# Who builds which table: row tables to VectorE, three pieces to GpSimd, two direct steps, and ScalarE's spreads in three portions

## The chip, the cores and the metric

One Trainium2 chip, all 8 cores. The same program runs on each; a core has all rows of the image and an eighth of its columns. The time is that of the slowest core, in microseconds of the device, as the median of several runs.

## The reference

Two layers work on x of shape (1, 16, 2048, 2048), channels M = 16. Each layer mixes the 16 channels of every pixel (t, s) with a matrix of its own for that pixel, which is a sum of a part that depends on the row and a part that depends on the column:

```
ret = einsum('BGMTS,GMN->BGNTS', x, w + I)
hq = einsum('BGMTS,BTGIM->BGITS', x, qw1);  ret += einsum('BGITS,BTGIM->BGMTS', hq, qw2)
hk = einsum('BGMTS,BSGIM->BGITS', x, kw1);  ret += einsum('BGITS,BSGIM->BGMTS', hk, kw2)
ret += x * qdd[t] + x * kdd[s]
```

So y = x (W + I + Q_t + K_s), where Q_t is diag(qdd) plus two outer products of qw1 and qw2 of row t, and K_s the same of column s. Layer 1 takes the result of layer 0. All is float32.

## The kernel before

A core's columns are 128 strips of two; a tile is 64 strips (128 columns) by half of the rows. There are four tiles: lane set 0 with blocks 0 and 1, then lane set 1 with blocks 1 and 0. In the partition dimension lie the channels together with interleaved row positions; a 64 by 64 matrix on half of the array applies the 16 by 16 matrix to four rows ("lanes") at once.

Each tile goes through four phases: k0 and q0 (layer 0, by columns and by rows), then q1 and k1. A phase is 32 groups of four matrices (UNITS), in 8 steps of four groups (STEP = 16 matrices). The list `rounds` (line 70) gives the order for PE, VectorE and ScalarE alike: tile 0's k0 alone; then for each tile 35 rounds in which q0 and, three rounds later, q1 run side by side; then rounds in which k1 of the tile and, one round later, k0 of the next run side by side. A group is 16 matmuls into one of 7 PSUM banks. VectorE adds the results of q0 and k1 to what is there (L514), ScalarE copies those of k0 and q1 (L543).

PE reads its matrices from a ring of two steps for each of two streams, "own" (k0, q0) and "swap" (q1, k1). A step is spread from a table into the ring (16 by 16 entries widened with zeros to four lanes): VectorE does it in one instruction (L483) for all of own and every other step of swap, ScalarE in four (L530), one for each lane, for the rest. The spread of the step after next is issued at the first group of each step (`next_spreads`), so the one of the next tile's k0 step 0 is issued by VectorE at group 28 of q0, and that of k1 at group 28 of q1.

Tables are built by `make` (lines 266 to 306) from factors that SP loads: multiply the outer products (L287), the diagonal (L294), add the two products (L297), for rows add the base matrix (L301), and the last sum (L306). An item is one step of 16 matrices:
- "first": a step of tile 0's first k table, built straight into its place. `DIRECT = 4`: steps 0 to 3, of which VectorE builds 0, 2 and 3, GpSimd 1.
- "piece": a quarter-size form of a whole column table, of which there are four (layer, block). VectorE builds it, SP writes it to DRAM (`save`, L372) and reads it back widened over lanes and positions (`load_columns`, L379) into k_table.
- "rows": one step of a q table for one layer, written to q_table. GpSimd builds them all, 16 for lane set 0 and then 16 for lane set 1, in the order of steps, layer 0 ahead of layer 1.

VectorE's makes stand by hand in its stream: item 0, the spread of step 0, item 1, the spread of step 1, item 2, and then `MAKES` says after which group of tile 0's k0 the others come. GpSimd works through its list as the factors come (three buffers; VectorE has four).

SP issues all transfers but one in one order by hand (lines 387 to 433): factor loads, the 16 chunks of tile 0's x (a chunk is four strips, two groups), the saves of the four pieces, and the first column tables. Then a loop over tiles: the k1 table where a new one is due, GpSimd's factor loads with x chunks of the next tile between them (six chunks fit beside the present tile), the next tile's k0 table, and then store by store, with an x load behind each from the third on, as chunks of the tile leave. `row_items` says which of GpSimd's factor loads come ahead of the stores and which between them. VectorE's factors, its diagonal, two piece buffers and the identity lie in the last four chunks of the second x region (`EARLY_CHUNKS`), and x loads of tile 1 into these wait until they are free.

## Time and profile before

| | us |
|---|---|
| median of 3 runs | 433.95 (433.19 to 434.54) |
| profiled execution | 428.93 |
| its span, slowest core (0) | 427.1 |
| spans of the other cores | 416.7 to 426.6 |
| PE busy in it | 320.8 |
| VectorE busy | 290.9 |
| ScalarE busy | 216.5 |
| GpSimd busy | 126.0 |

The span runs from the first to the last instruction of the slowest core; the execution's own time is 1.8 us longer. Busy shares are means over stages that differ: rows below that come from a stretch give its bounds in us from the start of the span. L numbers are lines of the kernel before. "outer", "inner" are the two x buffers, "prod" the PSUM banks. An engine's row in a timeline is start, duration, engine, line, operation, what it writes and reads, and in brackets how long the engine was idle before it and what ended that.

### The profile page before, as it was taken

How to read it: one execution, taken by the hardware profiler on the slowest of the kernel's cores; microseconds unless marked ns; L12 is line 12 of the kernel's file. 1: busy time of each engine (PE TensorE's matmuls, PEld its weight loads, DVE VectorE, ACT ScalarE, POOL GpSimd, SP SyncE). 2: the span in 40 equal slices, each digit the busy share in tenths (PEclk: the TensorE clock that was granted, in tenths of full speed). 3: DMA queues.
4: the chain of work that ended last, by engine and by line, in shares of the span. 5: the costliest groups of instructions: out<-in, count | busy, mean ns of one | idle time of the engine just before them, and what ended most of it. 6: DMA issues, size and time to landing. Idle time of an engine off the chain costs nothing.

```text
span 427.1 us, 18250 instructions; the slowest of 8 cores (416.7 to 427.1 us)
## 1 busy us (share of the span) xinstructions
PE 320.8 (75%) x8248; PEld 300.8 (70%) x8248; DVE 290.9 (68%) x386; ACT 216.5 (51%) x386; POOL 126.0 (30%) x170
## 2 busy tenths in 40 slices
PE   7575789767975877987946669399956796989990
PEld 7565688656874776977845568398845685879990
DVE  4726449647864749696965469478975775987880
ACT  1233467455744534676843437367844544774420
POOL 2533778994000000999154367000000000000000
PEclk9989999898989869899999999989998998999997
DMA  7999995381599978554799997700699992003998
GB/s 152 251 244 263 293 320 143 121 243 61 128 285 306 308 215 236 147 159 130 188 309 312 300 334 231 228 5 3 156 288 313 301 270 66 4 3 85 250 249 209
DMA packets 84700, 86.58 MB, mean 203 GB/s; under 512 B 12560, under 2 KB 79120, under 8 KB 84624
## 3 DMA queue, kind: packets, MB, share of 16 engines
q1 hardware_dynamic: 83584, 85.14, 70.3%
q8 instruction: 65, 1.06, 1.0%
q10 hardware_dynamic: 1040, 0.29, 0.3%
q14 instruction: 11, 0.09, 0.1%
HBM read 50.81 MB, written 34.60 MB: 200 GB/s over the span
## 4 chain that ended last, share of the span: by engine, by line
PE 41%; DMA 19%; issue 13%; DVE 10%; SPq 7%; POOL 7%; ACT 1%; POOLq 0%; DVEq 0%
PE prod L587 41%; DMA outer<-x_tiles 9%; DMA pool_factors<-q_factors 5%; DVE ring_own L483 3%; SPq L363 3%; DVE inner L514 2%; POOL pool_factors L287 2%; DVE outer L514 2%; DMA out_tiles<-outer 2%; POOL q_table L301 2%; SPq L351 2%; POOL q_table L306 1%; DMA columns<-outer 1%; DMA outer<-k_factors 1%; POOL q_table L294 1%
## 5 line engine op out<-in xcount | busy, mean ns | idle before, releaser
L587 PE MATMUL prod<-outer,ring_own 64*64 64x128 f32 x4096 | 268.9, 284 | 53.8 <-issue 22.5
L587 PE MATMUL prod<-inner,ring_swap 64*64 64x128 f32 x4096 | 264.4, 283 | 40.4 <-DMA outer<-x_tiles 27.6
L587 PEld LDWEIGHTS prod<-outer,ring_own 64*64 64x64 f32 x4096 | 246.0, 139 | 64.6 <-issue 38.3
L587 PEld LDWEIGHTS prod<-inner,ring_swap 64*64 64x64 f32 x4096 | 244.8, 138 | 49.3 <-issue 34.5
L543 ACT ACTIVATE inner<-prod 128x512 f32<-128x512 f32 x128 | 75.4, 599 | 111.5 <-PE prod L587 111.3
L514 DVE TENSOR_TENSOR outer<-prod,outer 128x512 f32<-128x512 f32 x128 | 85.9, 688 | 60.2 <-PE prod L587 59.7
L514 DVE TENSOR_TENSOR inner<-prod,inner 128x512 f32<-128x512 f32 x128 | 83.8, 686 | 29.4 <-PE prod L587 28.5
L543 ACT ACTIVATE outer<-prod 128x512 f32<-128x512 f32 x128 | 73.6, 601 | 59.1 <-PE prod L587 58.9
L287 POOL TENSOR_TENSOR pool_factors<-pool_factors 128x512 f32<-128x512 f32 x33 | 35.1, 1063 | 133.2 <-DMA pool_factors<-q_factors 123.6
L483 DVE TENSOR_TENSOR ring_own<-k_table,mask 128x1024 f32<-128x1024 f32 x32 | 38.8, 1212 | 13.3 <-DMA k_table<-columns 7.4
L483 DVE TENSOR_TENSOR ring_own<-q_table,mask 128x1024 f32<-128x1024 f32 x32 | 38.8, 1212 | 9.7 <-POOL q_table L306 7.9
L530 ACT ACTIVATE ring_swap<-k_table,same_e 128x256 f32<-128x256 f32 x64 | 36.5, 726 | 14.5 <-PE prod L587 14.5
L530 ACT ACTIVATE ring_swap<-q_table,same_e 128x256 f32<-128x256 f32 x64 | 37.5, 754 | 8.6 <-POOL q_table L306 4.3
L297 POOL TENSOR_TENSOR pool_factors<-pool_factors 128x256 f32<-128x256 f32 x33 | 25.6, 776 | 0.0
L301 POOL TENSOR_TENSOR q_table<-q_table,base_sb 128x256 f32<-128x256 f32 x32 | 24.1, 754 | 0.0
L306 POOL TENSOR_TENSOR q_table<-pool_factors,q_table 128x256 f32<-128x256 f32 x32 | 22.3, 697 | 4.6
L294 POOL TENSOR_TENSOR q_table<-same_m,pool_factors 128x256 f32<-128x256 f32 x32 | 21.1, 659 | 0.0
L483 DVE TENSOR_TENSOR ring_swap<-q_table,mask 128x1024 f32<-128x1024 f32 x16 | 19.4, 1212 | 1.1 <-POOL q_table L306 1.0
L483 DVE TENSOR_TENSOR ring_swap<-k_table,mask 128x1024 f32<-128x1024 f32 x16 | 19.4, 1211 | 0.0
L287 DVE TENSOR_TENSOR outer<-outer 128x512 f32<-128x512 f32 x7 | 5.1, 724 | 7.7 <-DMA outer<-k_factors 7.7
L562 PE MATMUL prod<-outer 128*128 128x128 f32 x56 | 7.9, 312 | 1.5 <-POOL outer L464 1.5
L562 PEld LDWEIGHTS prod<-outer 128*128 128x128 f32 x56 | 7.7, 227 | 1.5 <-POOL outer L464 1.5
(22 smaller groups left out, 18.5 us busy)
## 6 DMA issues: line engine op xcount, KB each, us to landing
outer<-x_tiles SPq DMA_DIRECT2D x64, 512.0 KB, 7.8
out_tiles<-outer SPq DMA_DIRECT2D x128, 256.0 KB, 5.8
pool_factors<-q_factors SPq DMA_DIRECT2D x32, 280.0 KB, 6.9
k_table<-columns SPq DMA_DIRECT2D x11, 512.0 KB, 9.1
columns<-outer SPq DMA_DIRECT2D x8, 128.0 KB, 6.3
outer<-k_factors SPq DMA_DIRECT2D x6, 140.0 KB, 6.6
outer<-k_factors SPq DMA_DIRECT2D x3, 280.0 KB, 9.5
outer<-k_factors ACTq DMA_DIRECT2D x1, 280.0 KB, 4.9
```

What stands on the lines that cost most here:

```text
L287: eng.tensor_tensor(second, second, first, ALU.mult).then_inc(multiplied_out[b], 1)
L294: eng.tensor_tensor(diag, same[:, :].rearrange("p (o n) -> p o n", o=1).broadcast_to([P, STEP, M]), of_diag, ALU.mult).then_inc(multiplied ...
L297: eng.tensor_tensor(rest, second[:, :, 0, :], second[:, :, 1, :], ALU.add).then_inc(summed[b], 1)
L301: eng.tensor_tensor(diag, diag, base_sb[:, layer, :].rearrange("p (o n) -> p o n", o=1).broadcast_to([P, STEP, M]), ALU.add).then_inc(summ ...
L306: eng.tensor_tensor(entries, rest, diag, ALU.add).then_inc(built[b], 1)
L363: sp.dma_start(there[h * HALF:(h + 1) * HALF], outer[half * HALF:(half + 1) * HALF, first:first + CHUNK_PAIRS, :, :].rearrange("p a t w -> ...
L483: dve.tensor_tensor(*spread_all(stream, at, mask)).then_inc(filled[stream]["dve"], 1)
L514: dve.tensor_tensor(there, products(*group), there, ALU.add).then_inc(dve_evac, 1)
L530: last = act.activation(ring[stream][:, at % RINGS, :, :, e], table_of(*streams[stream][at]), ACT.Copy, scale=same_e[:, e:e + 1])
L543: act.activation(tile_of(*group), products(*group), ACT.Copy).then_inc(act_evac, 1)
L562: pe.matmul(prod[:, j % BANKS, 0, :], ident, ident, start=True, stop=True)
L587: last = pe.matmul(prod[there * HALF:(there + 1) * HALF, bank(*group), j, :], ring[stream][rows, at % RINGS, one - first_matrix(tile, ph, ...
```

## The change

- `DIRECT` is 2: VectorE builds step 0 directly and GpSimd step 1; steps 2 and 3 of tile 0's first k0 come from DRAM, in a load of half the size of a table's half.
- VectorE's items are "first" 0, the piece of layer 0, block 0, and the row tables of steps 0 and 3 of lane set 0 in both layers (four). They are made after groups 4, 8, 12 and 16 of tile 0's k0.
- GpSimd's items are "first" 1, the other twelve row tables of lane set 0, the three other pieces, and the sixteen row tables of lane set 1.
- A piece is built in k_table's part for layer 1 (its first half), with no diagonal buffer of VectorE's; the first load of layer 1's table waits for all saves.
- SP's order is new: the two "first" loads go, saves 1 to 3 and tile 0's k1 table come after the x loads of tile 1 that fit, and tile 1's k0 table after them. Of lane set 1's factor loads three come between the stores of tile 0, eight ahead of those of tile 1 and five between them (before: none, eight, eight).
- ScalarE issues a spread in three portions, lane 0 at the first group of a step, lanes 1 and 2 at the second, lane 3 at the third. The first portion carries the waits and the last the signal.
- `EARLY_CHUNKS` is 3.

```diff
--- before.py
+++ after.py
@@ -39,9 +39,10 @@
 RINGS = 2
 FIRSTS = RANK + 1
 DEPTHS = {"dve": 4, "pool": 3}
-DIRECT = 4
-MAKES = {4: 3, 12: 4, 16: 5, 20: 6}
-EARLY_CHUNKS = 4
+DIRECT = 2
+SHARES = {0: ((0,),), 1: ((1, 2),), 2: ((3,),)}
+MAKES = {4: 2, 8: 3, 12: 4, 16: 5}
+EARLY_CHUNKS = 3
 WARMUPS = 28
 Q_LAG = 3
 K_LAG = 1
@@ -111,11 +112,15 @@
     def first_matrix(tile, ph, s):
         return SIDE - STEP * (s + 1) if backwards(tile, ph) else STEP * s
 
+    pieces = [(0, 0), (1, 0), (0, 1), (1, 1)]
+    by_vector = (0, 3)
     items = {
-        "dve": [("first", 0), ("piece", (0, 0)), ("first", 2), ("first", 3)] + [
-            ("piece", (layer, bl)) for layer, bl in ((1, 0), (0, 1), (1, 1))],
-        "pool": [("first", 1)] + [("rows", (s, layer, r)) for s in range(LANE_SETS) for r in range(STEPS)
-                                  for layer in range(LAYERS)],
+        "dve": [("first", 0), ("piece", (0, 0))] + [
+            ("rows", (0, layer, r)) for r in by_vector for layer in range(LAYERS)],
+        "pool": [("first", 1)] + [
+            ("rows", (0, layer, r)) for r in range(STEPS) if r not in by_vector for layer in range(LAYERS)] + [
+            ("piece", piece) for piece in pieces[1:]] + [
+            ("rows", (s, layer, r)) for s in range(1, LANE_SETS) for r in range(STEPS) for layer in range(LAYERS)],
     }
 
     with ExitStack() as ctx:
@@ -139,16 +144,14 @@
         pool_factors = sb("pool_factors", [P, DEPTHS["pool"], STEP, FACTORS])
 
         early = outer[:, 2 * PAIRS - SHARED_PAIRS - EARLY_CHUNKS * CHUNK_PAIRS:, :, :].rearrange("p a t w -> p (a t w)")
-        sizes = {"factors": DEPTHS["dve"] * STEP * FACTORS, "diag": STEP * M, "pieces": 2 * STEP * M, "ident": P}
+        sizes = {"factors": DEPTHS["dve"] * STEP * FACTORS, "ident": P}
         starts = dict(zip(sizes, [sum(list(sizes.values())[:i]) for i in range(len(sizes))]))
 
         def early_part(name):
             return early[:, starts[name]:starts[name] + sizes[name]]
 
         ident = early_part("ident")
-        pieces = early_part("pieces").rearrange("p (i r n) -> p i r n", i=2, r=STEP)
         factors = {"dve": early_part("factors").rearrange("p (i r f) -> p i r f", i=DEPTHS["dve"], r=STEP), "pool": pool_factors}
-        dve_diag = early_part("diag").rearrange("p (r n) -> p r n", r=STEP)
         columns = nc.dram_tensor("columns", [LAYERS, BLOCKS, HALVES, M, SIDE * M], F32).ap()
 
         prod = ctx.enter_context(nc.psum_tensor("prod", [P, BANKS, UNITS, P], F32))
@@ -192,12 +195,14 @@
             for at in last.values():
                 eng.wait_ge(*filled_by(stream, at))
 
-        def piece_at(i):
-
-            return sum(kind == "piece" for kind, _ in items["dve"][:i])
-
-        def built_by(b, kind, what):
+        def built_by(kind, what):
+            b = next(b for b in items if (kind, what) in items[b])
             return built[b], items[b].index((kind, what)) + 1
+
+        def piece_place(piece):
+
+            first = pieces.index(piece) * STEP
+            return k_table[:, 1, first:first + STEP, :]
 
         def base_of(tile):
 
@@ -234,13 +239,12 @@
 
         def table_wait(eng, tile, ph, s):
             if ph[0] == "q":
-                eng.wait_ge(*built_by("pool", "rows", (TILES[tile][0], LAYER[ph], s)))
+                eng.wait_ge(*built_by("rows", (TILES[tile][0], LAYER[ph], s)))
             elif (tile, ph) == (0, "k0") and s < DIRECT:
-                eng.wait_ge(*built_by("pool" if s == 1 else "dve", "first", s))
+                eng.wait_ge(*built_by("first", s))
             else:
                 part = first_matrix(tile, ph, s) * 2 // SIDE
-                direct = (LAYER[ph], part) == (0, 0)
-                eng.wait_ge(k_loaded[LAYER[ph]][part], (k_loads(tile) - direct) * 16)
+                eng.wait_ge(k_loaded[LAYER[ph]][part], k_loads(tile) * 16)
 
         def table_of(tile, ph, s):
             first = first_matrix(tile, ph, s)
@@ -274,19 +278,17 @@
             if kind == "first":
                 entries = k_table[:, 0, what * STEP:(what + 1) * STEP, :]
             elif kind == "piece":
-                entries = pieces[:, piece_at(i) % 2, :, :]
+                entries = piece_place(what)
             else:
                 lanes, layer, r = what
                 entries = q_table[:, layer, r * STEP:(r + 1) * STEP, :]
 
 
-            diag, rest = (entries, second[:, :, 0, :]) if b == "pool" else (dve_diag, entries)
+            diag, rest = entries, second[:, :, 0, :]
             eng.wait_ge(*factors_there(b, i))
             if i:
                 eng.wait_ge(built[b], i)
             eng.tensor_tensor(second, second, first, ALU.mult).then_inc(multiplied_out[b], 1)
-            if kind == "piece" and piece_at(i) >= 2:
-                eng.wait_ge(saved[piece_at(i) - 2], 32)
             if kind == "rows" and lanes:
                 ph = "q0" if layer == 0 else "q1"
                 before = streams[stream_of(ph)].index((lanes * BLOCKS - 1, ph, r))
@@ -345,8 +347,7 @@
                     elif tile > 1:
                         sp.wait_ge(stored[c], (tile - 1) * 32)
                 if tile == 1 and c >= CHUNKS - EARLY_CHUNKS:
-                    for n in range(LAYERS * BLOCKS):
-                        sp.wait_ge(saved[n], 32)
+                    sp.wait_ge(built["dve"], len(items["dve"]))
                 first = base_of(tile) + c * CHUNK_PAIRS
                 sp.dma_start(outer[:, first:first + CHUNK_PAIRS, :, :].rearrange("p a t w -> p a (t w)"),
                              strips(x, tile, c)).then_inc(x_loaded[tile % 2][c], 16)
@@ -365,16 +366,18 @@
                                      "p a t w -> p a (t w)")).then_inc(stored[c], 16)
 
             def save(n):
-                i = next(i for i, o in enumerate(items["dve"]) if o[0] == "piece" and piece_at(i) == n)
-                layer, bl = items["dve"][i][1]
-                sp.wait_ge(built["dve"], i + 1)
+                layer, bl = pieces[n]
+                sp.wait_ge(*built_by("piece", pieces[n]))
                 for half in range(HALVES):
                     sp.dma_start(columns[layer, bl, half].rearrange("m (s f) -> (m s) f", s=E),
-                                 pieces[:, n % 2, :, :].rearrange("p r n -> p (r n)")).then_inc(saved[n], 16)
+                                 piece_place(pieces[n]).rearrange("p r n -> p (r n)")).then_inc(saved[n], 16)
 
             def load_columns(tile, ph, part, lo, hi):
                 layer, bl = LAYER[ph], TILES[tile][1]
-                sp.wait_ge(saved[piece_at(items["dve"].index(("piece", (layer, bl))))], 32)
+                sp.wait_ge(saved[pieces.index((layer, bl))], 32)
+                if (tile, ph) == (0, "k1"):
+                    for n in range(len(pieces)):
+                        sp.wait_ge(saved[n], 32)
                 some = columns[layer, bl].rearrange("h m (r o) -> (h m) r o", o=M)[:, lo:hi]
                 sp.dma_start(k_table[:, layer, lo:hi, :].rearrange("p r n -> p (r n)"),
                              some.rearrange("p r n -> p (r n)").rearrange("p (o f) -> p o f", o=1).broadcast_to(
@@ -387,51 +390,50 @@
             load_factors(sp, "dve", 0)
             load_factors(sp, "pool", 0)
             load_x(0, 0)
-            load_factors(sp, "dve", 2)
             load_x(0, 1)
             load_factors(sp, "pool", 1)
+            load_x(0, 2)
             for half in range(HALVES):
                 sp.dma_start(base_sb[half * HALF:(half + 1) * HALF, :, :],
                              base.rearrange("l (p s) n -> s p l n", s=LANE_SETS)[0]).then_inc(base_loaded, 16)
-            load_x(0, 2)
-            load_factors(sp, "dve", 3)
             load_x(0, 3)
             save(0)
+            load_factors(sp, "pool", 2)
             load_x(0, 4)
-            load_factors(sp, "pool", 2)
+            load_factors(sp, "dve", 2)
             load_x(0, 5)
+            load_columns(0, "k0", 0, DIRECT * STEP, SIDE // 2)
+            load_columns(0, "k0", 1, SIDE // 2, SIDE)
+            load_factors(sp, "dve", 3)
+            load_factors(sp, "pool", 3)
+            load_x(0, 6)
+            load_x(0, 7)
+            load_factors(sp, "pool", 4)
             load_factors(sp, "dve", 4)
-            load_x(0, 6)
-            load_columns(0, "k0", 1, SIDE // 2, SIDE)
-            load_x(0, 7)
-            load_factors(sp, "pool", 3)
-            load_factors(sp, "dve", 5)
             load_x(0, 8)
             load_x(0, 9)
-            load_factors(sp, "pool", 4)
+            load_factors(sp, "dve", 5)
+            load_factors(sp, "pool", 5)
             load_x(0, 10)
-            load_factors(sp, "dve", 6)
             load_x(0, 11)
-            load_factors(sp, "pool", 5)
-            save(1)
+            load_factors(sp, "pool", 6)
             load_x(0, 12)
             load_x(0, 13)
-            load_factors(sp, "pool", 6)
+            load_factors(sp, "pool", 7)
             load_x(0, 14)
             load_x(0, 15)
-            save(2)
-            load_factors(sp, "pool", 7)
-            save(3)
+            load_factors(sp, "pool", 8)
 
             def columns_order(tile):
                 return range(CHUNKS - 1, -1, -1) if tile % 2 else range(CHUNKS)
 
             free = CHUNKS - SHARED_PAIRS // CHUNK_PAIRS
-            row_items = {0: (range(8, 17), range(0)), 1: (range(17, 25), range(25, 33))}
+            own_items = len(items["pool"]) - STEPS * LAYERS
+            row_items = {0: (range(9, own_items), range(own_items, own_items + 3)),
+                         1: (range(own_items + 3, own_items + 11), range(own_items + 11, len(items["pool"])))}
             for tile in range(len(TILES)):
-                if new_table(tile):
-                    if tile:
-                        wait_phase_spread(sp, tile - 1, "k1")
+                if tile and new_table(tile):
+                    wait_phase_spread(sp, tile - 1, "k1")
                     load_table(tile, "k1")
                 coming = list(columns_order(tile + 1))
                 sent = 0
@@ -443,6 +445,10 @@
                 if tile < LAST:
                     for n in range(sent, free):
                         load_x(tile + 1, coming[n])
+                    if tile == 0:
+                        for n in range(1, len(pieces)):
+                            save(n)
+                        load_table(tile, "k1")
                     if new_table(tile + 1):
                         wait_phase_spread(sp, tile, "k0")
                         load_table(tile + 1, "k0")
@@ -498,7 +504,6 @@
             spread("own", 0)
             make(dve, "dve", 1)
             spread("own", 1)
-            make(dve, "dve", 2)
             dve.wait_ge(base_loaded, 32)
             dve.tensor_tensor(base_sb[:, :, :], base_sb[:, :, :],
                               same_m[:, :].rearrange("p (o n) -> p o n", o=1).broadcast_to([P, LAYERS, M]),
@@ -519,17 +524,18 @@
                         make(dve, "dve", MAKES[group[2]])
                     if group == (0, "k0", GROUPS - 1):
                         spread("swap", 0)
-                        spread("swap", 1)
 
         @block.scalar
         def _(act):
-            def spread(stream, at):
+            def spread(stream, at, lanes=range(LANES)):
                 if spreader(stream, at) == "act":
-                    ready_to_spread(act, stream, at)
-                    for e in range(LANES):
+                    if lanes[0] == 0:
+                        ready_to_spread(act, stream, at)
+                    for e in lanes:
                         last = act.activation(ring[stream][:, at % RINGS, :, :, e], table_of(*streams[stream][at]),
                                               ACT.Copy, scale=same_e[:, e:e + 1])
-                    last.then_inc(filled[stream]["act"], 1)
+                    if lanes[-1] == LANES - 1:
+                        last.then_inc(filled[stream]["act"], 1)
 
             load_factors(act, "dve", 1)
             act.wait_ge(masks_ready, 4)
@@ -541,10 +547,11 @@
                     if ph in ("k0", "q1"):
                         act.wait_ge(multiplied, finished(*group))
                         act.activation(tile_of(*group), products(*group), ACT.Copy).then_inc(act_evac, 1)
-                for group in some:
-                    for stream, at in next_spreads(*group):
-                        spread(stream, at)
-                    if group == (0, "k0", GROUPS - 1):
+                for tile, ph, n in some:
+                    for stream, at in next_spreads(tile, ph, n - n % STEP_GROUPS):
+                        for lanes in SHARES.get(n % STEP_GROUPS, ()):
+                            spread(stream, at, lanes)
+                    if (tile, ph, n) == (0, "k0", GROUPS - 1):
                         spread("swap", 1)
 
         @block.tensor
```

## Rows read from the trace of the kernel before

**Rows 1.** Busy time by stage: stretch, length, busy (instructions), granted clock, DMA share, GB/s.

```profile
core 0: us, PE busy (x) PEld busy (x) DVE busy (x) ACT busy (x) POOL busy (x), PEclk, DMA share, GB/s
...
61.00:108.00 47.00, 36.57 (x1027) 34.16 (x1025) 33.83 (x44) 26.71 (x48) 36.20 (x49) 0.93 0.49 147
...
108.00:158.00 50.00, 37.20 (x992) 34.50 (x992) 33.14 (x43) 25.25 (x47) 0.00 (x0) 0.86 0.88 258
...
200.00:258.00 58.00, 39.87 (x1130) 36.44 (x1130) 37.27 (x49) 28.59 (x51) 27.41 (x37) 0.97 0.92 273
...
300.00:352.00 52.00, 38.44 (x1128) 35.49 (x1123) 38.11 (x50) 27.73 (x50) 0.00 (x0) 0.97 0.93 271
```

**Rows 2.** The chain of waits in order of time: start, duration, what.

```profile
96.55 0.70 POOL q_table L306
...
97.28 1.22 DVE ring_own L483
```

**Rows 3.** Timeline of VectorE, tile 0's and tile 1's q stages.

```profile
61.28 0.69 DVE L514 TENSOR_TENSOR inner<-prod,inner 128x512 f32<-128x512 f32 x1 [3.67 <-PE prod L587]
...
65.59 1.21 DVE L483 TENSOR_TENSOR ring_own<-q_table,mask 128x1024 f32<-128x1024 f32 x1
...
73.95 1.21 DVE L483 TENSOR_TENSOR ring_own<-q_table,mask 128x1024 f32<-128x1024 f32 x1
...
101.12 1.21 DVE L483 TENSOR_TENSOR ring_own<-k_table,mask 128x1024 f32<-128x1024 f32 x1
...
108.50 0.69 DVE L514 TENSOR_TENSOR outer<-prod,outer 128x512 f32<-128x512 f32 x1 [1.81 <-PE prod L587]
...
164.81 1.21 DVE L483 TENSOR_TENSOR ring_own<-q_table,mask 128x1024 f32<-128x1024 f32 x1
...
194.21 1.21 DVE L483 TENSOR_TENSOR ring_own<-k_table,mask 128x1024 f32<-128x1024 f32 x1
```

**Rows 4.** Timeline of GpSimd, the first operation of its ninth and seventeenth items.

```profile
64.91 1.06 POOL L287 TENSOR_TENSOR pool_factors<-pool_factors 128x512 f32<-128x512 f32 x1 [1.51 <-DMA pool_factors<-q_factors]
...
97.39 1.05 POOL L287 TENSOR_TENSOR pool_factors<-pool_factors 128x512 f32<-128x512 f32 x1
```

**Rows 5.** A factor load at 68.9: the line and its time to landing.

```profile
L318 SPq DMA_DIRECT2D pool_factors<-q_factors x1: 327/327/327, 68.9 to 68.9; - x1
...
DMA to landing us min/median/max: 3.0/3.0/3.0
```

**Rows 6.** Timeline of VectorE, one operation beside GpSimd and one alone.

```profile
10.98 0.97 DVE L294 TENSOR_TENSOR outer<-same_m_of_piece,outer 128x256 f32<-128x256 f32 x1
...
21.60 0.42 DVE L294 TENSOR_TENSOR outer<-same_m,outer 128x256 f32<-128x256 f32 x1
```

**Rows 7.** PE's first chunk in its timeline; the first column table and its landing.

```profile
11.10 2.03 PE L587 MATMUL prod<-outer,ring_own 64*64 64x128 f32 x32 [1.65 <-DMA outer<-x_tiles]
...
L379 SPq DMA_DIRECT2D k_table<-columns x1: 2738/2738/2738, 23.3 to 23.3; - x1
...
DMA to landing us min/median/max: 9.9/9.9/9.9
```

**Rows 8.** The last two x chunks of tile 0: issue, times to landing.

```profile
L351 SPq DMA_DIRECT2D outer<-x_tiles x2: 1052/1250/1447, 46.3 to 47.8; - x2
...
DMA to landing us min/median/max: 9.8/9.9/10.0
```

**Rows 9.** The costliest groups: total busy us, mean ns, idle before.

```profile
L301 POOL TENSOR_TENSOR q_table<-q_table,base_sb 128x256 f32<-128x256 f32 x32 | 24.1, 754 | 0.0
```

**Rows 10.** The last save, then tile 1's k0 table: issue, times to landing.

```profile
L372 SPq DMA_DIRECT2D columns<-outer x2: 320/546/772, 52.3 to 52.7; - x2
...
DMA to landing us min/median/max: 5.3/6.3/7.3
...
L379 SPq DMA_DIRECT2D k_table<-columns x2: 519/561/603, 90.6 to 91.2; - x2
...
DMA to landing us min/median/max: 8.0/9.1/10.2
```

**Rows 11.** Who waited for whom: total us, times, longest.

```profile
PEld prod L587 <- ACT inner L543: 14.4, 14, 1.9
```

## The prediction

> **What bounds the kernel now.** Read the stage table first [rows 1]. Tile 0's pair of q phases (61 to 108 us) has the data engines only half busy and PE busy 36.57 of 47 us; the k stages after it (108:158, 200:258, 300:352) run with the DMA share near 0.9. So there are two kinds of stage: q stages bound by engines or by tables, and k stages bound by transfers. Then the chain of waits in order of time [rows 2]: around 97 us it goes from GpSimd's last sum of a q row table (L306) to VectorE's spread of it (L483). GpSimd sets the end of tile 0's q stage.
>
> How much it costs stands in VectorE's timeline [rows 3]. It clears the first q0 group at 61.28. The spreads of step 2 and step 4 start at 65.59 and 73.95, so a step takes (73.95 - 65.59) / 2 = 4.18 us when tables are there. The k table of tile 1 is spread four steps later: unhindered at 73.95 + 4 x 4.18 = 90.7, in fact at 101.12. GpSimd's lateness costs 10.4 us. Tile 1, with its tables ready, needs 194.21 - 164.81 = 29.4 us for the six steps that take 35.5 here. GpSimd itself never rests after 64.91: 97.39 - 64.91 = 32.48 us for eight row tables, 4.06 each [rows 4]. Its factor loads are not what limits it there, they land in 3.0 us [rows 5].
>
> **Part 1: which engine builds the rows.** Four of tile 0's sixteen row tables go to VectorE, at rounds 4, 8, 12 and 16 of k0. Each costs it four operations and one more sum. Alone such an operation of 256 columns takes 0.42 us, beside GpSimd up to 0.97 [rows 6], so a table is 2.4 to 3.9 us. With the spread of 1.21 that is at most 5.1 us in a step, and a step of k0 in tile 0 lasts on average (61.28 - 11) / 8 = 6.3 us, since it waits for x. I put the makes at nothing; the cover is this wait for x. Without it they would cost up to 4 x (3.9 - 2.4) = 6 us. VectorE loses two "first" tables and three pieces in return.
> The Trainium skill, "SBUF — State Buffer", section "SBUF: two separate sides", says VectorE and GpSimd share one port pair that is held for a whole instruction, also by a VectorE operation with two SBUF inputs. The 0.97 against 0.42 [rows 6] agrees with it; by that rule the makes sit at the upper price, 3.9 us, which still fits under the step.
>
> Steps 2 and 3 of tile 0's k0 are no longer built directly: their table goes through DRAM. Before, the first table that did so was issued at 23.3 and landed at 33.2 [rows 7]. SP has two "first" loads fewer ahead of the save now and asks for this half as large table near 21; I put its landing at 29, so PE stands still before chunk 4 for some microseconds. A chunk is two groups and takes PE 2.03 us when its data are there [rows 7]: from the spread at 30 the twelve chunks left need 12 x 2.03 = 24.4 us, to 54.6, and chunk 15 lands after that. So this costs nothing either; its cover is again the x queue, and with the table at 33 it would cost 2 to 3 us.
>
> GpSimd then has one "first", twelve rows and three pieces before tile 1. Its eighth row table is fed by the load that SP issues directly after x chunk 15. Before, chunk 15 was issued at 47.8 and landed some 9.8 us later, at 57.6 [rows 8]. The bytes ahead of it hardly change (one factor load, 0.28 MB, and 0.25 MB of saves go, 0.25 MB of table and one more GpSimd load come), but five loads made of 280-byte pieces leave this stretch, and four of them come back as whole rows. I take 2 us off for that (bounds 0 and 4): 55.6. The eighth row load lands about 1 us later, and the table is done at 56.6 + 4.06 = 60.7. Four more rows: 76.9. By then step 7 is not waited for: it is due near 86.
>
> **Part 2: the three pieces come after the rows, and their tables with them.** This is the new wait. A piece is a row without its L301 (754 ns [rows 9], with its gap about 0.8), so 3.3 us; three end at 76.9 + 9.9 = 86.8. Their factor loads hide: issued three items ahead, 3.0 us each. SP now saves them, and only then loads the tables. In a calm queue a transfer of 280 KB landed in 3.0 us [rows 5]; a save of 128 KB in the busy one took 5.3 to 7.3 [rows 10]. I take 3.5 plus 0.5 for issue: 90.8. Then four loads of 512 KB follow: k1's two halves, tile 1's k0 halves. VectorE waits for the third, because it spreads tile 1's k0 step 0 at round 28 of q0, ahead of its own next evacuations. Two such loads behind two x chunks took 8.0 and 10.2 us [rows 10]. The third is issued 1.2 us after the first, and with 1.5 MB to move I put its landing 8.2 us after the first issue: 99.0. So VectorE, which could go on near 88 to 91, stands some 8 to 11 us, and goes on at 99.0 instead of 101.12: 2.1 us earlier. The old load of tile 1's k0 table, issued at 90.6 [rows 10], was hidden behind the rows, and that of tile 0's k1 stood ahead of the q stage; now the tables set the end of the stage.
> Behind this wait on VectorE are the evacuations of q0 groups 29 to 31, so q1's last groups on PE, and the spread that opens k1. Before, 7.4 us passed from the spread at 101.12 to the first k1 evacuation at 108.50, with ScalarE spreading the last q1 step late. That spread is now long done. I take 1.2 us off: 105.2 instead of 108.5, together **-3.3 us**. Bounds: everything early (x chunk 15 at 53.6, tables in 6 us) gives 94.8 and so -7.5; everything late (57.6, saves 5.5, third table 11 us) gives 105.8 and +3.5.
>
> **Part 3: three factor loads move into tile 0's k stage.** They are issued behind rounds 1, 3 and 5, ahead of x chunks of tile 1, in a stage that moves 258 GB/s at a DMA share of 0.88 [rows 1]: 0.84 MB are 0.84 / 0.3 = **+2.8 us**. Bounds: 0, if the stage is held by latency, and 5. The next k stage loses its last three (of eight), which stand behind its x loads: -0.3. The stages 200:258 (eight such loads) and 300:352 (none) in [rows 1] differ by 6 us, so about 1 us for each of those ahead of an x load.
>
> **Part 4: ScalarE's spread cut into 1, 2 and 1 lanes over three rounds.** It removes a block of four activations in front of an evacuation, and adds nothing. PE's weight loads waited 14.4 us in all for ScalarE's evacuations of inner [rows 11], nearly all in k stages, where x is late anyway. I take -0.8; bounds 0 and -4. If a spread finished in round 2 came too late it would cost at most a round, about 1 us, each time; there is a round and a half in reserve.
>
> Sum: -3.3 + 2.8 - 0.3 - 0.8 = -1.6 us. The profiled execution took 428.93 us, its span 427.1 and 1.8 around it. So 427.3 in that execution; the median of the runs shown is 5.0 us above it, which gives **432.3 us**.
>
> **Rivals.**
> 1. The saved pieces come late (slower). One mechanism: everything of part 2 is one string, x chunk 15, eighth row, four rows, three pieces, save, third table, and nothing in it overlaps. It decides when the third table lands later than about 102.5. With chunk 15 at 57.6, saves of 5.5 us and a third table after 10.5 us it lands at 58.6 + 4.1 + 16.2 + 9.9 + 6 + 10.5 = 105.3: 4.2 us after the old point, less 1.2, plus 2.8, less 0.3: +5.5, so 439.4; nearer the middle, 437. For it: the landings of 8 to 10 us in [rows 10]. Against it: the queue is empty when these loads start. Chance 0.29.
> 2. The string is shorter and the factor loads in the k stage cost little (clearly faster). Third table at 97, +1 instead of +2.8, and the split gives 2 us: -4.1 - 1.2 + 1 - 0.3 - 2 = -6.6, 427.4; nearer the middle, 429.5. For it: the DMA share of tile 0's k stage is 0.88 and not 1 [rows 1]. Chance 0.22.
> 3. The change does not do what it says for the q stage: PE is held up elsewhere in the q stage as soon as the tables are early, by its own stream. The stretches that the profile calls issue are such stops; then q0 reaches round 28 near 97 anyway and the table wait vanishes in it: no change from q, +1.7 for the rest, 435.6. Chance 0.11.
> The Trainium skill, "Runtime: NRT & Kernel Launch", section "Instruction fetch mechanics", says the fetch of the next block of instructions is mostly hidden. Were it always so, rival 3 would fall to nothing.
>
> **Chances.** Forecast 0.38, rivals 0.29, 0.22, 0.11. 0.3% is 1.3 us, about what a measurement of this kernel can tell from no change. Of the forecast 0.22 lies below 432.65, 0.13 within the bound and 0.03 above it; of rival 1 0.27 is slower and 0.02 within; rival 3 is split 0.06 and 0.05. Faster 0.22 + 0.22 = 0.44; same 0.13 + 0.02 + 0.06 = 0.21; slower 0.03 + 0.27 + 0.05 = 0.35. The likeliest case has 430.5 to 434.5 as its own range. The whole range, 428.2 to 438, leaves out the ends of rivals 1 and 2.
>
> **What would show it.** Right: GpSimd's L306 for q_table ends before 80 in tile 0 and three shorter items follow; q0 steps of about 4.2 us without a wait for GpSimd; then one wait of VectorE's ring_own spread for DMA k_table<-columns of 8 us or more, ending near 99; the first k1 evacuation near 105; tile 0's k stage some 3 us longer. Wrong: no such wait (then the gain is up to 8 us larger), or rows on GpSimd that start late because their loads do, or VectorE's makes pushing the k0 stage of tile 0 past 61.

## The result, and the profile after

The changed kernel takes 434.37 us (median of 12 runs, 430.26 to 437.3), the kernel before in the same set of runs 430.42 (12 runs). The ratio is 1.0117, with a 95% interval of 1.0062 to 1.0171: slower by 1.2%. (The 433.95 of before on which the forecast stood was the median of three runs.) The forecast of 432.3 us was a gain of 0.4%; the sign was wrong. Ratios here leave out executions that fell into a slower state, while medians in us take all of them, so the quotient of two medians can differ from the ratio by about one per cent.

The stage table of the changed kernel, slowest core (core 2, span 428.5 us; columns as in [rows 1]):

```profile
61.00:108.00 47.00, 35.14 (x1009) 32.80 (x1003) 31.71 (x43) 26.05 (x46) 23.04 (x31) 0.93 0.56 151
...
108.00:158.00 50.00, 35.63 (x976) 32.32 (x970) 33.15 (x43) 26.86 (x47) 2.54 (x4) 0.93 0.93 277
```

GpSimd is busy 23 us of tile 0's q stage in place of 36 [rows 1], and the k stage behind it has transfers at 0.93 where it had 0.88. VectorE's timeline shows what the first stages became, beside [rows 3]:

```profile
58.02 0.69 DVE L519 TENSOR_TENSOR inner<-prod,inner 128x512 f32<-128x512 f32 x1 [2.97 <-PE prod L594]
...
62.33 1.21 DVE L489 TENSOR_TENSOR ring_own<-q_table,mask 128x1024 f32<-128x1024 f32 x1
...
70.68 1.21 DVE L489 TENSOR_TENSOR ring_own<-q_table,mask 128x1024 f32<-128x1024 f32 x1
...
87.28 0.69 DVE L519 TENSOR_TENSOR inner<-prod,inner 128x512 f32<-128x512 f32 x1 [4.24 <-PE prod L594]
...
99.39 1.22 DVE L489 TENSOR_TENSOR ring_own<-k_table,mask 128x1024 f32<-128x1024 f32 x1 [4.36 <-DMA k_table<-columns]
...
106.89 0.69 DVE L519 TENSOR_TENSOR outer<-prod,outer 128x512 f32<-128x512 f32 x1 [3.35 <-PE prod L594]
```

The first q0 group is cleared 3.3 us earlier (58.02 against 61.28), a step takes (70.68 - 62.33) / 2 = 4.18 us as before, no spread waits for GpSimd any more, and in its place stands the wait for the column table until 99.39. The first k1 evacuation is 1.6 us earlier on this core; as the mean over the eight cores, read off the same row of each, it is 106.2 against 109.7. So at this point the changed kernel is ahead. GpSimd's last sums, of the last row of tile 0 and of the last piece, in its timeline:

```profile
75.14 0.70 POOL L308 TENSOR_TENSOR q_table<-pool_factors,q_table 128x256 f32<-128x256 f32 x1
...
85.22 0.69 POOL L308 TENSOR_TENSOR k_table<-pool_factors,k_table 128x256 f32<-128x256 f32 x1
```

and the four table loads behind the saves (duration ns, issue times, times to landing):

```profile
L382 SPq DMA_DIRECT2D k_table<-columns x4: 540/558/637, 89.9 to 91.8; - x4
...
DMA to landing us min/median/max: 6.3/7.8/8.8
```

The lead is lost later. With the spread of own step 0 of each phase as the mark, as the mean over the cores, the seven stretches up to the start of tile 3's q stage last 56.0, 46.3, 54.1, 38.0, 56.4, 41.4 and 50.7 us before and 53.0, 45.9, 56.0, 39.2, 55.5, 40.9 and 53.0 after: 3.5 us are won in the first two and 4.0 lost in the other five, 1.9 in tile 0's k stage, 1.2 in tile 1's q stage, 2.3 in tile 2's k stage. These are two single executions, which differ by 1.3 us as wholes (430.26 against 428.93) where the medians differ by 4.0: the stretches show where time went, and not how much in the median. What is new in all of them is ScalarE. The chain of the kernel before, shares by engine:

```profile
PE 41%; DMA 19%; issue 13%; DVE 10%; SPq 7%; POOL 7%; ACT 1%; POOLq 0%; DVEq 0%
```

and of the changed kernel:

```profile
PE 37%; DMA 21%; ACT 10%; issue 9%; POOL 7%; SPq 7%; DVE 7%; POOLq 0%; DVEq 0%
```

ScalarE has gone from 1% to 10% of the chain. Who waited for whom, changed kernel (total us, times, longest):

```profile
PEld prod L594 <- ACT inner L549: 19.1, 18, 2.1
PEld prod L594 <- ACT outer L549: 18.6, 17, 1.7
...
PEld prod L594 <- ACT ring_swap L535: 9.9, 10, 1.4
```

Before, the second and third of these rows were 2.2 and 0.8 us:

```profile
PEld prod L587 <- ACT outer L543: 2.2, 4, 1.4
...
PEld prod L587 <- ACT ring_swap L530: 0.8, 2, 0.4
```

One step of tile 1's q stage in the changed kernel, first in the chain (start, duration, what):

```profile
174.93 0.80 ACT ring_swap L535
175.73 0.43 ACT outer L549
176.16 1.19 ACT ring_swap L535 x2
177.34 0.44 ACT outer L549
177.78 0.72 issue
178.50 2.88 PE prod L594 x94
```

then in ScalarE's timeline:

```profile
174.44 0.60 ACT L549 ACTIVATE outer<-prod 128x512 f32<-128x512 f32 x1 [0.86 <-PE prod L594]
174.93 0.80 ACT L535 ACTIVATE ring_swap<-q_table,same_e 128x256 f32<-128x256 f32 x1
175.50 0.66 ACT L549 ACTIVATE outer<-prod 128x512 f32<-128x512 f32 x1
176.06 1.28 ACT L535 ACTIVATE ring_swap<-q_table,same_e 128x256 f32<-128x256 f32 x2
177.13 0.63 ACT L549 ACTIVATE outer<-prod 128x512 f32<-128x512 f32 x1
177.67 0.73 ACT L535 ACTIVATE ring_swap<-q_table,same_e 128x256 f32<-128x256 f32 x1
178.20 0.62 ACT L549 ACTIVATE outer<-prod 128x512 f32<-128x512 f32 x1
179.69 0.60 ACT L549 ACTIVATE outer<-prod 128x512 f32<-128x512 f32 x1 [0.87 <-PE prod L594]
180.58 0.60 ACT L549 ACTIVATE outer<-prod 128x512 f32<-128x512 f32 x1 [0.29 <-PE prod L594]
```

and PE's weight load that ends the stop:

```profile
178.47 0.17 PEld L594 LDWEIGHTS prod<-outer,ring_own 64*64 64x64 f32 x2 [1.51 <-ACT outer L549]
```

Both views name the evacuation, but that one had ended at 177.76, 0.7 us before. What ends just before 178.47 is the last lane of the spread, at 178.40, and it gives the signal, four microseconds after the evacuation of the step's first group began. It is the same in the other stops: over the eight cores these waits for outer evacuations come to 17.9 us a core, and 16.4 of them end about 0.07 us after a last lane. So this row too is in the main a wait for the spread's signal under another name. At PE's own pace a group comes every 0.89 us (179.69 to 180.58), four of them in 3.6 us. Two steps further on, and again two later (185.7, 195.5), the chain has the same pieces.

Counted by this mark, stops of PE's weight loads that end within 0.1 us of a last lane come to 4.5 us a core before and 27.7 after. Most of that is no new time: the stops named issue fell from 72.4 to 55.8 us a core, and all stops together only rose from 111.9 to 117.9.

### The profile page after: what moved, and what is told of

It reads as the page before. It is cut to its first block, busy times and chain, and to the rows that moved or that the text cites. A ratio compares the mean times of both kernels' runs of the same rounds, so it can differ in the third digit from the quotient of the medians.

```text
span 428.5 us, 18231 instructions; the slowest of 8 cores (421.6 to 428.5 us)
## 1 busy us (share of the span) xinstructions
PE 326.0 (76%) x8248; PEld 303.8 (71%) x8248; DVE 294.7 (69%) x386; ACT 223.4 (52%) x386; POOL 121.2 (28%) x162
## 4 chain that ended last, share of the span: by engine, by line
PE 37%; DMA 21%; ACT 10%; issue 9%; POOL 7%; SPq 7%; DVE 7%; POOLq 0%; DVEq 0%
PE prod L594 37%; DMA outer<-x_tiles 10%; ACT ring_swap L535 6%; DMA pool_factors<-q_factors 6%; SPq L364 3%; POOL pool_factors L291 2%; ACT outer L549 2%; DMA out_tiles<-outer 2%; DVE ring_own L489 2%; DVE inner L519 2%; DMA k_table<-columns 2%; SPq L352 2%; ACT inner L549 2%; DMA outer<-k_factors 1%; DVE outer L519 1%
## 5 line engine op out<-in xcount | busy, mean ns | idle before, releaser
L594 PE MATMUL prod<-inner,ring_swap 64*64 64x128 f32 x4096 | 268.0, 284 | 45.3 <-DMA outer<-x_tiles 22.2
L594 PEld LDWEIGHTS prod<-inner,ring_swap 64*64 64x64 f32 x4096 | 245.7, 139 | 55.3 <-issue 26.3
L549 ACT ACTIVATE inner<-prod 128x512 f32<-128x512 f32 x128 | 77.0, 602 | 107.3 <-PE prod L594 107.2
L549 ACT ACTIVATE outer<-prod 128x512 f32<-128x512 f32 x128 | 77.7, 607 | 68.6 <-PE prod L594 68.6
L291 POOL TENSOR_TENSOR pool_factors<-pool_factors 128x512 f32<-128x512 f32 x32 | 34.0, 1062 | 86.0 <-DMA pool_factors<-q_factors 75.2
L535 ACT ACTIVATE ring_swap<-k_table,same_e 128x256 f32<-128x256 f32 x64 | 42.0, 735 | 14.5 <-PE prod L594 14.5
L489 DVE TENSOR_TENSOR ring_own<-k_table,mask 128x1024 f32<-128x1024 f32 x32 | 38.7, 1212 | 14.4 <-DMA k_table<-columns 14.4
L535 ACT ACTIVATE ring_swap<-q_table,same_e 128x256 f32<-128x256 f32 x64 | 44.4, 757 | 0.0
L296 POOL TENSOR_TENSOR q_table<-same_m,pool_factors 128x256 f32<-128x256 f32 x28 | 19.0, 680 | 37.8 <-DVE ring_own L489 37.8
L303 POOL TENSOR_TENSOR q_table<-q_table,base_sb 128x256 f32<-128x256 f32 x28 | 21.1, 753 | 0.6 <-DVE base_sb L508 0.6
L308 POOL TENSOR_TENSOR q_table<-pool_factors,q_table 128x256 f32<-128x256 f32 x28 | 19.5, 697 | 4.0
## 6 DMA issues: line engine op xcount, KB each, us to landing
outer<-q_factors SPq DMA_DIRECT2D x4, 280.0 KB, 10.4
```

The source lines that it names most:

```text
L291: eng.tensor_tensor(second, second, first, ALU.mult).then_inc(multiplied_out[b], 1)
L296: eng.tensor_tensor(diag, same[:, :].rearrange("p (o n) -> p o n", o=1).broadcast_to([P, STEP, M]), of_diag, ALU.mult).then_inc(multiplied ...
L303: eng.tensor_tensor(diag, diag, base_sb[:, layer, :].rearrange("p (o n) -> p o n", o=1).broadcast_to([P, STEP, M]), ALU.add).then_inc(summ ...
L308: eng.tensor_tensor(entries, rest, diag, ALU.add).then_inc(built[b], 1)
L489: dve.tensor_tensor(*spread_all(stream, at, mask)).then_inc(filled[stream]["dve"], 1)
L535: last = act.activation(ring[stream][:, at % RINGS, :, :, e], table_of(*streams[stream][at]), ACT.Copy, scale=same_e[:, e:e + 1])
```

## The experiments

Theory A: the split of ScalarE's spreads makes the loss. Theory B: the three factor loads between tile 0's stores make it. Theory C: the late column tables do, since they take back the gain of the early rows. The variants ran in four groups, each on a chip of its own and beside runs of the kernel before on that chip; ratios are to those (median 439.2, 437.0, 438.5 and 438.5 us in the four groups, against 430.4 in the first timing). A time in us or a stage length of one group is therefore not quite comparable with that of another. Waits given as means are over the eight cores of the profiled execution.

**Whole spreads in the changed kernel.**

```diff
-SHARES = {0: ((0,),), 1: ((1, 2),), 2: ((3,),)}
+SHARES = {0: ((0, 1, 2, 3),)}
```

> The changed kernel, with each of ScalarE's spreads issued whole again behind the first group of its step (four activations in a row), everything else as changed. Theory A (the split of the spreads costs time: the signal of a spread comes two rounds later and PE waits for it and for ScalarE's evacuations in turn): this is 3 to 5 us faster than the changed kernel, so within 1 us of the kernel before or faster, and PE's idle time put down to ScalarE (outer evacuations 18.6 us and ring_swap 9.9 us at the weight loads of the changed kernel) falls below 8 us. Theory B (the factor loads put between the stores of tile 0, and not the split, cost the time): no change against the changed kernel, some 4 us above the kernel before. Theory C (the loss is the late column tables in tile 0's q stage): also no change.

0.9981 (0.9915 to 1.0047). Without the split the rest of the change is worth nothing that can be measured. The waits of PE's weight loads for ScalarE's outer evacuations and ring_swap fall from 17.9 and 10.4 us (means, changed kernel) to 1.0 and 0.1. The slowest core's rows:

```profile
PEld prod L594 <- ACT inner L549: 14.6, 15, 1.8
...
PEld prod L594 <- ACT outer L549: 0.9, 2, 0.7
```

**The split alone, on the kernel before.** The same three portions (SHARES, the `lanes` argument of `spread`) and nothing else of the change.

> The kernel before with one edit: ScalarE's spreads in three portions (lane 0, lanes 1 and 2, lane 3, behind the first, second and third group of a step). Theory A: 3 to 5 us slower than before, the loss in the stages after tile 0, most where transfers don't bind. Theories B and C: within 1 us of before; my forecast on record had -0.8 us for this part.

1.0325 (1.023 to 1.0421): 3.2% slower, more than the whole change. The waits are the same:

```profile
PEld prod L591 <- ACT outer L546: 20.0, 16, 2.5
...
PEld prod L591 <- ACT ring_swap L532: 10.0, 10, 1.5
```

Stops that end at a last lane are 31.4 us a core here. Theory A holds; it expected 3 to 5 us, and the loss is 9 us by the medians and 14 by the ratio.

**Without the three paced loads.**

```diff
-            row_items = {0: (range(9, own_items), range(own_items, own_items + 3)),
-                         1: (range(own_items + 3, own_items + 11), range(own_items + 11, len(items["pool"])))}
+            row_items = {0: (range(9, own_items), range(0)),
+                         1: (range(own_items, own_items + 8), range(own_items + 8, len(items["pool"])))}
```

> The changed kernel without the three factor loads between tile 0's stores: they come after these stores, and the later ones are shifted so that tile 1 has eight ahead of its stores and eight between them, as before the change. Theory B: 2.5 to 3 us faster than the changed kernel in tile 0's k stage (56.0 us there as the mean over cores against 54.2 before), partly given back (1 us) in tile 1's k stage. Theory A: nothing, or under 1 us.

1.0154 (1.0057 to 1.0252), no better than the changed kernel. Tile 0's k stage is 55.4 us as the mean, against 56.0 with the loads (on another chip). Theory B falls as the main cause.

**Whole spreads, pieces ahead of the last four row tables (e4 in what follows).** GpSimd's order is steps 1, 2, 4, 5, the three pieces, steps 6 and 7; in SP's loop over the factor loads:

```diff
                 for i in row_items.get(tile, (range(0),))[0]:
                     load_factors(sp, "pool", i)
+                    if tile == 0 and i >= 12 and i < 15:
+                        save(i - 11)
+                    if i == 14:
+                        load_table(tile, "k1")
+                        wait_phase_spread(sp, tile, "k0")
+                        load_table(tile + 1, "k0")
```

> The changed kernel with whole spreads, and GpSimd building the three pieces after eight row tables (steps 1, 2, 4, 5) and ahead of the four of steps 6 and 7; the saves and both column tables are issued at once behind them. The wait of VectorE for the column table at 91 to 99 us should be gone. If that wait is worth what the timeline shows, the first k1 evacuation comes 5 to 8 us earlier than in the kernel with whole spreads alone (near 99 to 101 instead of 106), and the whole is as much faster: 423 to 426 where before is 430. Rival: the row tables of steps 6 and 7 come 10 us later and take the wait's place (due near 80 and 84 us, built near 79 and 87), and only 1 to 3 us are gained.

> The kernel of e4 again (the change with whole spreads and the pieces ahead of the last four row tables), unedited. If the late column tables are what ate the gain, it is again 1 to 2.5% faster than before (first timing 0.983), with no wait of VectorE for a column table in tile 0's q stage; if its first timing was luck, it is within 0.5% of before as whole spreads alone were (0.998).

0.9826 (0.9724 to 0.9928), and again 0.98 (0.971 to 0.9891). The wait for the column table is gone on all eight cores, where whole spreads alone had 6.1 us of it in the mean. The first k1 evacuation moves from 108.4 to 105.7 on the same chip, and stands at 105.0 in the second timing (means), so 2.7 to 3.4 us and not the 5 to 8 expected: in time the rival's price was nearer, though the whole gained 1.6 and 1.8% over whole spreads alone. How the rest of that gain arises behind this point is not shown. VectorE on the slowest core of the second run:

```profile
86.06 1.21 DVE L492 TENSOR_TENSOR ring_own<-q_table,mask 128x1024 f32<-128x1024 f32 x1
...
92.90 0.69 DVE L522 TENSOR_TENSOR inner<-prod,inner 128x512 f32<-128x512 f32 x1 [5.03 <-PE prod L597]
...
100.94 1.21 DVE L492 TENSOR_TENSOR ring_own<-k_table,mask 128x1024 f32<-128x1024 f32 x1
...
107.27 0.69 DVE L522 TENSOR_TENSOR outer<-prod,outer 128x512 f32<-128x512 f32 x1 [1.81 <-PE prod L597]
```

The spread of k_table no longer waits, but it now starts at 100.94: VectorE stood 5 us for PE before 92.9, as it did 4.2 before 87.28 in the changed kernel. So theory C is right that the tables held the stage, and behind them stood another stop.

**How the split costs.** The changed kernel again, then two other ways of issuing a spread.

> The changed kernel itself, unedited, beside the variants of this call: 1.2% slower than before by its first timing, so 1.006 to 1.018 again. All theories alike.

1.0046 (0.9991 to 1.01), less than at the first timing (1.0117), and just under what was expected.

```diff
+SHARES = {0: ((0, 1),), 1: ((2, 3),)}
```

> The changed kernel with ScalarE's spreads in two halves, lanes 0 and 1 behind the first group of a step, lanes 2 and 3 behind the second. Theory A1 (what costs is the late signal: the last lane is issued behind the evacuation of the third group, so PE, which then has one group left in the step, waits for it each time): the signal is a round earlier, PE's waits for ring_swap (9.9 us at the weight loads) go to under 3 us and most of the loss of 1.3% goes. Theory A2 (what costs is the chopping: each activation between two evacuations has its own start-up and pushes the evacuations): about two thirds of the loss stays, 1.008 or more, and PE's waits for ScalarE's outer evacuations stay above 12 us.

0.9995 (0.9951 to 1.004). The two waits are 0.4 (outer evacuations) and 1.5 us (ring_swap) in the mean.

```diff
+SHARES = {1: ((0, 1, 2, 3),)}
```

> The changed kernel with ScalarE's spreads whole, but issued behind the second group of a step in place of the first. Theory A1: as slow as the changed kernel or slower (1.010 to 1.020 of before), since the signal comes as late. Theory A2: as fast as with whole spreads (0.998).

1.0042 (0.9994 to 1.009). PE waits 9.1 us for ring_swap (mean), as with three portions, but only 1.2 for the outer evacuations. The two waits side by side, slowest core of the two-halves kernel and then of the late one:

```profile
PEld prod L594 <- ACT ring_swap L535: 1.7, 5, 0.3
...
PEld prod L594 <- ACT outer L549: 0.2, 1, 0.2
```

```profile
PEld prod L594 <- ACT ring_swap L535: 8.0, 6, 1.4
...
PEld prod L594 <- ACT outer L549: 0.9, 4, 0.4
```

So a late signal alone gives PE's wait for ring_swap (A1), and chopping in two costs nothing (against A2). The 17 us that are named after outer evacuations with three portions are no sign of A2: they end at the last lane, as shown above. By that mark the stops are 2.7 us a core with whole spreads, 8.5 with halves, 23.7 with the late whole ones and 27.7 with three portions. In time these four are 0.998, 1.000, 1.004 and 1.005 to 1.012: the order is as A1 has it, but neighbours are within each other's intervals, and the late one missed the 1.010 to 1.020 that A1 expected. It is as slow as the changed kernel of its own group (1.0046).

Where the split costs its time shows between the changed kernel and the halves of this group, on one chip: 39.2 against 37.5 us in tile 1's q stage, 41.4 against 40.6 in tile 2's, 57.4 against 56.4 and 53.5 against 52.1 in the k stages of tiles 1 and 2, and nothing in tile 0's k stage (55.9 against 56.2).

**The split inside the changed kernel, on one chip.**

> The changed kernel unedited, in one call with the one that has whole spreads, since the timings of the two so far (1.012 and 1.005 against 0.998) come from different calls and their intervals touch. Theory A: 0.6 to 1.3% slower than the next one.

> The changed kernel with whole spreads, unedited from its first run. Theory A: equal to before within 0.5% and 0.6 to 1.3% faster than the changed kernel of this call. If the difference is under 0.3%, the split is not what makes the change slower, though alone on the kernel before it cost 3%.

442.0 us (12 runs) with the split, ratio 1.0091 (1.0005 to 1.0178); 436.79 us (6 runs) without, before 438.47, so 0.996 by the medians, without an interval. The medians differ by 5.2 us, 1.2% of 437, again without an interval. Over the three timings the changed kernel is 1.0046 to 1.0117 and whole spreads are 0.9981, so the split costs between 0.7 and 1.4% within the change, 3 to 6 us. On the kernel before it costs more, and why is open.

**Steps 2 and 3 built directly again**, in the kernel with the pieces moved up: `DIRECT = 4`, VectorE's items and loads as before for them, its row tables after groups 8, 12, 16 and 20.

> The kernel of e4 (whole spreads, pieces ahead of the last four row tables; 0.983 of before) with steps 2 and 3 of tile 0's k0 built directly by VectorE again, its four row tables one makes-place later (groups 8 to 20, and the loads with them). My prediction put the two steps through DRAM at nothing, hidden behind the x queue: then the k0 stage ends within 1 us of e4's (54.8 as the mean over cores) and the whole is the same. Rival: the 9 us in which PE stands still before chunk 4 are on the path, and the stage ends 2 to 4 us earlier; or the two more loads of small packets make it 1 to 3 us later.

0.9955 (0.9897 to 1.0013) where e4 has 0.983 and 0.98. Its stop before chunk 4 is gone (PE's wait for ring_own there falls from 8 or 9 us to under 1), but PE now stands for x there, mostly 1 to 3 us at a time, and four of the cores once more for 4 to 5 us near 36 us. The k0 stage is 2.1 us longer, 56.9 against 54.8 (on another chip; 54.6 to 55.3 in the other variants of its own). The two steps through DRAM are a gain: the second end of the rival. The whole lost more than that stage, and the rest is not traced.

**Halves on e4, and e4 without the paced loads (e9).**

> e4 with ScalarE's spreads in two halves behind the first and the second group. By what the two-round variant showed (no wait for ScalarE, 0.9995) the same as e4 within 0.5%; if halves help the evacuations, 1 to 3 us faster.

0.987 (0.9809 to 0.993): not told apart from e4.

> e4 without the three factor loads between tile 0's stores (eight ahead of tile 1's stores and eight between them instead). My prediction priced these loads at +2.8 us: then this is 2 to 3 us faster than e4. The first trial on the changed kernel showed nothing of it: then it is the same as e4 within 0.5%.

0.9814 (0.9757 to 0.9871): the same as e4. Tile 0's k stage is 53.2 against 54.9 in the mean, so the loads cost that stage 1.7 us, and the end does not show it.

**The kernel before against itself.**

> The kernel before, unedited, timed against itself and profiled beside the variants: the ratio should be 1 within 0.5%. Its stages on this chip are the measure for the others.

0.9984 (0.9936 to 1.0032). The intervals here reach 0.4 to 1.0% to either side; smaller differences are not read.

**The last row's load ahead of the tables.** e9, and SP issues the factor load of GpSimd's last row table in front of the column tables, where in e4 it stood behind their wait for the saves.

```diff
-                    if i == 14:
+                    if i == 15 and tile == 0:
                         load_table(tile, "k1")
```

> e4 without the three paced loads, and with the factor load of the last row table (step 7, layer 1) issued ahead of the column tables and not behind their wait for the saves. In e4 GpSimd idles 7.2 us for that load, and VectorE 5.0 us for PE right after; if that row is what PE waits for, the first k1 evacuation comes 3 to 5 us earlier than in e4 and the whole is 2 to 4 us faster than e4 (0.972 to 0.978 of before). If PE's stop there is its own stream (the stretches called issue), it is the same as e4 (0.98).

0.9684 (0.9623 to 0.9746), 425.99 us where before is 438.47 (0.972 by these medians): the fastest of all, and better than both kernels. GpSimd's wait for that load, of e4:

```profile
91.94 1.06 POOL L292 TENSOR_TENSOR pool_factors<-pool_factors 128x512 f32<-128x512 f32 x1 [7.17 <-DMA pool_factors<-q_factors]
```

is gone. The stage itself, of the new kernel:

```profile
89.54 0.69 DVE L522 TENSOR_TENSOR inner<-prod,inner 128x512 f32<-128x512 f32 x1 [4.13 <-PE prod L597]
...
98.54 1.21 DVE L492 TENSOR_TENSOR ring_own<-k_table,mask 128x1024 f32<-128x1024 f32 x1
...
104.97 0.69 DVE L522 TENSOR_TENSOR outer<-prod,outer 128x512 f32<-128x512 f32 x1 [1.81 <-PE prod L597]
```

The stop before 89.54 stands as it did: it was not the row. The first k1 evacuation is at 104.7 in the mean, 1.5 us ahead of e9's 106.2 and 0.3 ahead of e4's 105.0, not 3 to 5. By the ratios the whole gained 1.3% over e9, by the medians 0.6% (0.977 and 0.972), and the two ran on different chips. So what this one load is worth is not settled; that the kernel with all three edits is faster than before is.

## Why the prediction was wrong

The step that failed is part 4, ScalarE's spread in portions: "removes a block ... and adds nothing", with "a round and a half in reserve", priced at -0.8 us. Measured, it costs 3 to 6 us inside the change and 3.2% alone. The forecast looked at the one wait that the block could end, PE's wait for evacuations of inner (14.4 us, [rows 11]), and that wait hardly fell: 17.2 us in the mean before, 15.7 after. What it did not look at is the pace of the q stages, where a round lasts 0.89 us and the spread's last lane comes behind the third evacuation. That a late spread "would cost at most a round, about 1 us, each time" was written down and then given no weight; on the slowest core it came too late ten times under the name ring_swap (up to 1.4 us) and most of 17 times under that of the outer evacuations (up to 1.7). The reserve of a round and a half was not there: the last lane waits for the third evacuation, and PE has one group of the step left. Without part 4 the forecast's other terms add up to -0.8 us, 0.998, and the changed kernel with whole spreads measured 0.9981.

Part 1 held. The last row table ended at 75.8 us (forecast 76.9), the last piece at 85.9 (86.8). VectorE's four tables stayed under the x queue; beside GpSimd its operations were 0.86 to 0.97 us as [rows 6] had it. The table of step 2 was spread at 27.5 (forecast 30) and VectorE had stood 10.05 us for it; tile 0's k0 stage ended 3.0 us earlier, not 2. That this step costs nothing was right, and too cautious: direct building costs 2.1 us of that stage, by the run that went back to it. PE did stand before chunk 4, for 8 to 9 us, and the stage ended earlier all the same. Which of the small transfers that saves is not separated.

Part 2, the new wait, held nearly to the number: third table at 99.0 forecast, spread at 99.39 (98.9 in the mean); first k1 evacuation -3.3 us forecast, -3.5 in the mean over the cores. One term in it was off. VectorE was to stand 8 to 11 us and stood 5.4 in the mean, because PE stopped by itself for some 4 us on the way. That is rival 3's mechanism at work inside the forecast's case, and it lowers what moving the tables up can give. The profile names no reason for such a stop ("issue"), but it has one mark. PE's weight loads stood 4.07 us until 85.48, and in that time the core received one 16 KB packet of the kind "instruction":

```profile
85.48 0.18 PEld L594 LDWEIGHTS prod<-outer,ring_own 64*64 64x64 f32 x1 [4.07 <-issue]
```

and of the DMA queues between 81.4 and 85.5 (packets, MB, share of the 16 engines):

```profile
q8 instruction: 1, 0.02, 1.6%
```

The packet had landed at 84.25, 1.2 us before PE went on. Over the eight cores of the changed kernel 72 of the 120 unexplained stops above 1.5 us end 1.1 to 1.7 us after such a packet, and times of that kind are 9% of the span. That points to PE waiting for its own instructions; no run varied it. By the Trainium skill, "Runtime: NRT & Kernel Launch", section "Instruction fetch mechanics", block fetches are mostly hidden. The 4.07 us here speak against it, and with it goes the reason for setting rival 3 to nothing.

Part 3 was mis-sized: the three loads were put at +2.8 us. The stage that has them became 1.9 us longer, of which the two trials without them give 0.6 and 1.7 back; at the end of the kernel neither shows a difference.

With the measured terms the sum is -3.5 + 1.9 and 3 to 6 for the split, so +1.4 to +4.4 us or 0.3 to 1.0%, where 1.2% (0.6 to 1.7) was measured. The split adds nothing to tile 0's k stage, so no time is counted twice. Rival 1, the slower case of the forecast, had its mechanism in the late tables. They came on time, so the right sign stood there for a wrong reason.

## What to carry to other kernels

Splitting a long helper operation among the rounds of a pipeline moves its completion signal as well as its block. Count from the last portion to the consumer in rounds of the fastest stage, not of the average one, before calling the split free. And when a producer is sped up, look for the next table, save and load behind it in the same queue: here the early rows brought nothing measurable until the pieces were built ahead of the last rows. And look at what ended just before a stop, and not only at the name that the profile gives it: most waits put down to evacuations here ended with the spread's signal.

## What the runs showed of the hardware

A half-size column table through DRAM, which kept PE standing for 8 to 9 us, still gave a shorter stage than building the same two steps directly from factors in 280-byte pieces (54.8 against 56.9 us; that run also moved VectorE's row tables one place later). PE's stops in tile 0's q stage came in the changed kernel (4.07 us until 85.48), in e4 (4.87 until 91.11) and in the fastest kernel (3.97 until 87.75) alike, whatever the tables did (before, none there was above 1.9 us), and each ended 1.2 to 1.4 us after a 16 KB packet of instructions had landed; over all eight cores of the kernel before, 88 of 156 unexplained stops above 1.5 us end so. And the median of the same kernel before was 430.4 us in the first timing and 437.0 to 439.2 in the later ones, more than the effect studied, so the verdicts rest on ratios to the kernel before on the same chip.
